# Earlier square roots, later transposes of one tile and later kernel rows in a fused attention and feed-forward kernel

## What was changed

The roots of tiles 4, 5 and 6 move ahead of evictions on ScalarE; from tile 7 on a root is taken three tiles ahead (two before), behind the copy of a transpose. The transposes of tile 4 come one group of matmuls later. VectorE runs one tile ahead with its sums from tile 5 on (tile 6 before). The four kernel rows are computed beside tiles 10 to 13 (8 to 11 before). The load of the second bias `b2` waits until all tiles of the input have landed.

```diff
             sync.wait_ge(s_x[6], 16)
             sync.dma_start(small_sb[:, :], small[:, :]).then_inc(s_small, 16)
+            sync.wait_ge(s_x[NT - 1], 16)
             sync.dma_start(b2_sb[:, :], b2t[:, :]).then_inc(s_b2, 16)
...
             transposes(3)
-            for i in range(7, 11):
+            for i in range(7, 12):
                 values(i)
             transposes(4)
-            for i in range(11, 16):
+            for i in range(12, 16):
                 values(i)
...
-            for t in range(6):
+            for t in range(5):
                 stats(t)
                 normalise(t)
-            stats(6)
-            for t in range(6, NT):
+            stats(5)
+            for t in range(5, NT):
                 if t + 1 < NT:
                     stats(t + 1)
                 normalise(t)
...
             xn_out(3)
-            for i in range(7, 10):
+            value_out(7)
+            rstd(4)
+            for i in range(8, 12):
                 value_out(i)
-            rstd(4)
-            value_out(10)
             xn_out(4)
-            for i in range(11, 15):
-                value_out(i)
             rstd(5)
+            value_out(12)
+            value_out(13)
+            rstd(6)
+            value_out(14)
             value_out(15)
             for t in range(4, NT):
                 value_out(2 * t + 8)
-                if t == 5:
-                    rstd(6)
-                if 5 <= t < NT - 2:
-                    rstd(t + 2)
                 if t + 1 < NT:
                     xn_out(t + 1)
+                if t + 3 < NT:
+                    rstd(t + 3)
                 value_out(2 * t + 9)
-                if 8 <= t < 12:
-                    kernel_row(t - 8)
+                if 10 <= t < 14:
+                    kernel_row(t - 10)
```

## What the kernel has to compute

```python
xn = layernorm(x)                          # (4, 4096, 1024), eps 1e-5
v = (xn @ w_in.T)                          # 8 heads of 128
probs[h] = 1/(std*sqrt(2 pi)) * exp(-0.5*((k - q - off)/std)**2)
att = einsum('hqk,bhkd->bhqd', probs, v) @ w_out.T
ffn = relu(xn @ w1 + b1) @ w2 + b2         # width 4096
out = x + att + ffn
```

## Baseline

| what | value |
|---|---|
| time, median of 3 runs | 609.08 us (608.71 to 610.06) |
| the profiled execution, its own time | 610.41 us |
| its span on the slowest core (core 7) | 608.9 us |
| its spans over the 8 cores | 605.0 to 608.9 us |
| granted TensorE clock, core 7 / cores 0 and 3 | 0.994 / 1.000 |
| TensorE busy | 592.2 us (97%) |
| VectorE / ScalarE / GpSimd busy | 28% / 24% / 10% |
| chain that ended last: TensorE / DMA | 94% / 3% |
| TensorE idle in the first 125 us, waiting for a normalised tile | 5.8 us in 5 waits, the longest 3.1 |
| TensorE idle in the same stretch, waiting for evictions into `vt` | 1.8 us in 2 waits |

### Profiler output for the unedited kernel

How to read it: one execution, slowest core, us unless ns; L and a number is a source line. 1 busy time by engine, 2 the same in 40 slices (tenths; PEclk the granted TensorE clock), 3 DMA queues, 4 the chain that set the end, 5 groups by cost and what they waited for, 6 DMA issues and landing times.

```text
span 608.9 us, 7933 instructions; the slowest of 8 cores (605.0 to 608.9 us)
## 1 busy us (share of the span) xinstructions
PE 592.2 (97%) x3068; PEld 286.8 (47%) x3068; DVE 171.5 (28%) x314; ACT 144.1 (24%) x247; POOL 62.2 (10%) x56
## 2 busy tenths in 40 slices
PE   6779999999999999999999999999999999999997
PEld 6654446554444444444444444444444444444443
DVE  4555734444301221303031211203030211213033
ACT  3444763110032112030302122130303121120300
POOL 8000117970000000000000000000000000000000
PEclk9998999999999999999999999999999999999999
DMA  8990077208980000620800035062000000112033
GB/s 174 251 322 16 2 112 111 56 1 131 150 135 1 0 1 1 88 51 1 139 0 1 0 52 88 0 95 45 0 1 0 1 1 1 72 67 104 34 136 141
DMA packets 17827, 39.31 MB, mean 65 GB/s; under 512 B 1152, under 2 KB 1152, under 8 KB 17792
## 3 DMA queue, kind: packets, MB, share of 16 engines
q0 software_dynamic: 12752, 29.36, 26.4%
q1 hardware_dynamic: 5040, 9.46, 4.2%
HBM read 51.40 MB, written 8.39 MB: 98 GB/s over the span
## 4 chain that ended last, share of the span: by engine, by line
PE 94%; DMA 3%; DVE 1%; issue 1%; POOL 0%; ACT 0%; ACTq 0%; DVEq 0%; POOLq 0%
PE pb L304 36%; PE pb L286 36%; PE pb L228 9%; PE pb L267 9%; DMA acc<-xp 3%; PE pb L249 2%; PE pb L215 1%; DVE xntm L377 0%; POOL win_sb L149 0%; POOL acc L146 0%; ACTq L427 0%; ACT vt L438 0%; DVE st L358 0%; DVE acc L419 0%; DVEq L360 0%
## 5 line engine op out<-in xcount | busy, mean ns | idle before, releaser
L304 PE MATMUL pb<-w2p,hid 128*128 128x512 bf16 x1024 | 223.5, 379 | 0.0
L286 PE MATMUL pb<-xn,w1p 128*128 128x512 bf16 x1024 | 223.5, 379 | 0.0
L419 DVE TENSOR_TENSOR acc<-pb,acc 128x512 f32<-128x512 f32 x128 | 88.5, 692 | 353.5 <-PE pb L304 353.5
L499 ACT ACTIVATE hid<-pb,small_sb 128x512 bf16<-128x512 f32 x128 | 87.9, 687 | 354.8 <-PE pb L286 354.8
L286 PEld LDWEIGHTS pb<-xn,w1p 128*128 128x128 bf16 x1024 | 100.2, 98 | 120.8
L304 PEld LDWEIGHTS pb<-w2p,hid 128*128 128x128 bf16 x1024 | 100.2, 98 | 120.8
L228 PE MATMUL pb<-win_sb,xn 128*128 128x512 bf16 (+1 forms) x336 | 66.0, 347 | 3.5 <-ACT vt L438 1.8
L267 PE MATMUL pb<-wout_sb,att 128*128 128x512 bf16 x256 | 55.7, 379 | 0.0
L228 PEld LDWEIGHTS pb<-win_sb,xn 128*128 128x128 bf16 x336 | 31.9, 100 | 31.1 <-issue 11.9
L267 PEld LDWEIGHTS pb<-wout_sb,att 128*128 128x128 bf16 x256 | 24.9, 98 | 29.5
L196 POOL TENSOR_TENSOR acc<-acc,b_sb 128x1024 f32<-128x1024 f32 x16 | 37.0, 2341 | 0.0
(11 more groups left out here) (33 smaller groups left out, 100.1 us busy)
## 6 DMA issues: line engine op xcount, KB each, us to landing
w1p<-w POOLq DMA_DIRECT2D x4, 2048.0 KB, 16.9
w2p<-w POOLq DMA_DIRECT2D x4, 2048.0 KB, 16.5
out<-acc SPq DMA_DIRECT2D x32, 256.0 KB, 2.4
acc<-xp POOLq DMA_DIRECT2D x15, 512.0 KB, 25.2
win_sb<-wint POOLq DMA_DIRECT2D x4, 512.0 KB, 15.9
wout_sb<-woutt POOLq DMA_DIRECT2D x1, 2048.0 KB, 16.9
acc<-xp SPq DMA_DIRECT2D x1, 512.0 KB, 3.5
xh<-xp POOLq DMA_DIRECT2D x1, 512.0 KB, 35.7
```

Of the source, the lines that this page charges most:

```text
L286: mm = pe.matmul(pb[4 + g1 % 4][:, :], w1p[p % 2][:, col:col + 128], xn[:, dc * TOK + c * 512:dc * TOK + (c + 1) * 512], start=(dc == 0), ...
L304: mm = pe.matmul(pb[g2 % 4][:, :], hid[i % 2][:, b * 512 + tt * 128:b * 512 + (tt + 1) * 128], w2p[p % 2][:, b * 1024 + gq * 512:b * 1024 ...
L419: v.tensor_tensor(dst, pb[g2 % 4][:, :], dst, op=ALU.add).then_inc(s_fin, 1)
L499: sc.activation(hid[i % 2][:, b * 512:(b + 1) * 512], pb[4 + g1 % 4][:, :], AF.Relu, bias=small_sb[:, blk:blk + 1]).then_inc(s_relu, 1)
```

## Forecast, written ahead of the run

TensorE was taken to bound the kernel: core 7 gains 8.0 - 1.9 = 6.1 us, core 0 gains 3.1 and ends at 601.9. The slowest core, and so the time, was put at 602.8 us, range 600.5 to 605.5.

## On the chip

The kernel needs nearly the same time, 0.48% less.

The changed kernel took 606.84 us (median of 6 runs, 605.83 to 607.23) against 609.57 us for the kernel before in the same comparison: a ratio of 0.9952, 95% interval 0.9934 to 0.9969. One of the six runs of the kernel before was a slow one, 691.05 us; ratio and interval go by the fast runs alone, and the median of its other five is 609.08 us. The forecast was 602.8 us, in a range of 600.5 to 605.5.

What follows compares the result with a forecast made beforehand.

Steps and rivals of the forecast that it cites:

- two waits for normalised tiles: TensorE's waits of 1.96 us before tile 4's transposes and 3.05 us before tile 6's; removing them gives back 5.0 us per core.
- a new wait for the output weights: At the projection's start, since their load follows the last kernel row: about 1.9 us of new wait on every core.
- a landing at 102.6 us and a start at 100.76: Output weights forecast to land at 102.6 us on TensorE's old scale, where the projection began at 100.76 us.
- 16.9 us from issue to landing on core 7: Output weights' load time used in the forecast: 77.46 + 16.9 = 94.4 us was the landing before the change.
- 8.2 was reckoned: Delay of the output weights' issue from moving the last kernel row two tiles later: 2 x (3.50 + 0.61) = 8.2 us.
- the first network weights lengthened the landing: Strongest slower case: their load shares DMA engines, wait exceeds 5 us, clock falls, near 611 us; slower by over 0.2%: 0.02.
- 8.0 on the slowest core and 5.0 on a core at full clock: Gain before the new wait: 5.0 us from tile waits on every core, about 3.0 more from clock on core 7.
- The half clock behind the wait of tile 6: On core 7, a stretch at granted clock 0.60 after the long wait; about 3.0 us forecast to come back.
- The slack at the early tiles: With roots moved up and tile 4 transposed one group later, slack of about 1 us or more at tiles 4, 5, 6.

## Looking back

### Why the forecast was wrong

The direction was right, and so were the parts that it named: two waits for normalised tiles go, and a new wait for the output weights comes. Both sides were mis-sized, the loss far more than the gain. The forecast also set the time equal to the span of the slowest core; in the two profiled executions the time is 1.5 and 1.6 us longer than that span (610.41 against 608.9, 606.87 against 605.3). So of the 4.0 us between forecast and result, 2.5 lie in the span (605.3 against 602.8).

**The cause of the small gain: the late load of the output weights cost 7.3 us.** The change computes the four rows of Gaussian weights two tiles later, and the load of the output weights is issued behind the last of them. With the rows alone put back, the kernel took 599.56 us instead of 606.84; with the rows left late and only the load issued earlier, 599.33. In the kernel before, late rows alone cost 6.9 us (615.99 against 609.10), of which the wait and the slow stretch behind it show 5.4 on the slowest core.

**The step that failed: the new wait taken as 1.9 us "on every core".** (Its own figures, a landing at 102.6 us and a start at 100.76, make 1.8.) The forecast took the landing time of one core, 16.9 us from issue to landing on core 7, and applied it to all. The rest of that sum was right: on core 0 the time from the issue to the point where the projection needs the weights shrank by 8.25 us (23.29 to 15.04), where 8.2 was reckoned. But the landing already spread from 14.6 to 18.6 us over the cores before, which cost nothing while nobody waited; after, it was 16.3 to 19.9, and the metric takes the slowest core. There the wait was 4.8 to 5.2 us. The longest landing of the kernel before, 18.6 us, would have given 3.6 us by the same sum (18.6 - 15.04).

Whether the first network weights lengthened the landing further stays open. They are now issued 8.7 us behind the output weights instead of 17.2, and move beside them. With them issued 22.2 us behind, the output weights landed 1.2 us sooner in the mean of the cores (17.3 us instead of 18.5), and the kernel took 604.92 us, a step not fully clear of the intervals. But in the kernel before with the late rows alone they follow after 9.1 us, and the output weights landed after 17.4 us in the mean, no later than in the five profiles with no load within 16 us behind (means of 16.8 to 17.6).

On core 0 the distance adds up: 4.83 us of wait, 2.80 of half clock and 0.56 of waiting for normalised tile 5, which is not the load's doing, make 8.2 of the 8.6 us by which its span exceeds that of the kernel with the load issued earlier (605.3 against 596.7).

**The gain was larger than forecast.** With the load issued earlier, so that no core waits for it, the change brings 9.8 us (609.10 to 599.33), where the forecast had 8.0 on the slowest core and 5.0 on a core at full clock. Core 0, at full clock, went from 605.0 to 596.7 us, by 8.3. Of these, 5.3 are the waits at tiles 4, 5 and 6 (1.96, 0.23 and 3.14 us). Another 1.8 were missed: the root was also moved behind the copy of the transposes, so the copy comes earlier, and a tile takes 3.90 us instead of 4.10, over nine tiles. With the root alone put back ahead of the copy, in the kernel with the load issued earlier, a tile took 4.09 us again and the kernel 602.32 us instead of 599.33. Some 1.2 us on this core were not traced; the later load of `b2` and VectorE's earlier sums were not tried alone. The half clock behind the wait of tile 6 is gone too, about 3 us on core 7, as forecast.

**The slack at the early tiles** was forecast at about 1 us or more for tiles 4, 5 and 6. It came out smaller. From the end of a tile's normalising to the start of its transposes pass 0.25 to 0.65 us at tile 4, 0.25 to 0.62 at tile 5 and 0.84 to 1.22 at tile 6, over the cores; about 0.25 of that passes even where TensorE waits. It was enough but for one wait, 0.56 us at tile 5 on core 0.

### What to carry to other kernels

When a change moves work later, follow everything that hangs on it in program order: here a load with 5 to 9 us to spare, by core, was issued 8 us later, because it stood behind a small computation on the same queue. Take the time of a load that nobody waits for from all cores and use the slowest; its spread is hidden until the wait appears. Price the slow stretch that can follow a wait of TensorE as well, here 1.2 to 2.8 us on six of eight cores. A load that depends on nothing belongs ahead of the computation that it happens to follow.

### What the runs showed that was not expected

- The same wait can end either way for the clock: with the first network weights loaded later, a core that waited 2.69 us kept full clock and one that waited 2.63 us lost 1.7 us to the lower one (15.66 against 13.97 us for 64 matmuls). Before the change, all cores waited some 3.1 us at tile 6, and only four of them (1, 2, 6 and 7) lost clock behind it.
- The same 2048 KB took 14.6 to 19.9 us to land, by core and run.
- A weight operand that is copied into place 0.2 us before the running group of matmuls ends costs 0.2 us at the seam, and the profile shows hardly any idle time there.
